# Attention with head groups outside and token halves inside, token operands streamed

## What was changed

A set is now numbered n = 2 g + half, with head group g outside. Weights are loaded, summed and split once per group; S1 and S4 get slots of their own, in the room of the first token operands B11 and B21. The token operands of the first half are stored as well, and from set 1 on each product's token operand is loaded from memory into one of four buffers, the former rooms of T2, T3, T4 and T1. Output and normalisation for the feed-forward follow the new order: the first eight tiles of tokens are complete only after unit 29.

```diff
-    SLOT = {"A11": 0, "S1": 0, "A12": 1, "S4": 1, "A22": 2, "S2": 3, "S3": 4}
+    SLOT = {"A11": 0, "A12": 1, "A22": 2, "S2": 3, "S3": 4, "S1": 5, "S4": 6}
...
-        if name == "S1":
-            act.wait_ge(self.q_done, self.products("P1", 1, n))
+        if g:
+            self.await_slot(act, name, g)
+        elif name == "S1":
+            act.wait_ge(self.q_done, self.products("P1", 1, 0))
+            operands.await_first_stored(act)
         elif name == "S4":
-            act.wait_ge(self.q_done, self.products("P2", 1, n))
...
+            act.wait_ge(self.q_done, self.products("P2", 1, 0))
+            operands.await_first_stored(act)
...
+    def store_first(self, sp, names, stored):
+        for name in names:
             for part in (HI, LO):
...
+                sp.dma_start(self.scratch[0, STREAMED.index(name), part, :, :, :], self.operand(name)[part].bitcast(F32)).then_inc(stored, 16)
+
+    def await_first_stored(self, eng):
+        eng.wait_ge(self.step_stored[0], 32 * 4 + 32 * 2)
+
+    BUFFERS = ("T2", "T3", "T4", "T1")
...
+    def load(self, sp, weights, n, j):
+        m, slot = self.streamed(n, STREAMED[j])
+        if m < 4:
+            user, visit = {"T2": "P6", "T3": "P7", "T4": "P4", "T1": "P5"}[self.BUFFERS[slot]], 0
+            sp.wait_ge(self.blocks_stored, 16 * 6 + 32 * 5)
+        else:
+            user, visit = CHAIN[(m - 4) % len(CHAIN)], 1 + (m - 4) // len(CHAIN)
+        sp.wait_ge(weights.q_done, weights.products(user, 1, visit))
+        for part in (HI, LO):
+            sp.dma_start(self.operand(self.BUFFERS[slot])[part].bitcast(F32), self.scratch[n % 2, j, part, :, :, :]).then_inc(self.loaded[slot], 16)
...
+            keys_and_values(0)
+            operands.store_first(sp, ("B11", "B21"), operands.step_stored[0])
+            for u in range(UNITS):
+                n, q = u // 2, u % 2
                 if q == 0:
...
+                    if n % 2 == 0:
+                        weights.load_wo(sp, wo_g, n // 2)
+                    elif n + 1 < SETS:
+                        weights.load(sp, wq_g, (n + 1) // 2)
+                    keys_and_values(u + 1)
+                    if n == 0:
+                        operands.store_first(sp, ("T2", "T3", "T4", "T1", "B22"), operands.blocks_stored)
+                        stream(1, 0, 1)
+                    stream(n + 1, 2, 3)
+                else:
+                    stream(n + 1, 4)
+                    if u + 1 < UNITS:
+                        keys_and_values(u + 1)
+                    stream(n + 1, 5, 6)
+                    stream(n + 2, 0, 1)
...
+                if q == 0 and n + 1 == SETS:
+                    pool.wait_ge(q_read, read("C21", 1, n))
+                    for j in range(8):
+                        if j == 4:
+                            pool.wait_ge(q_read, read("C12", 1, n))
+                        feed.ln.power(pool, j)
+                        feed.apply(pool, 0, j)
...
+                else:
+                    final_statistics(4, 8)
...
+                if n + 2 == SETS:
+                    final_statistics(0, 4)
```

More of the change, by code:

```diff
@@ L149, in build @@
     v_scr = nc.dram_tensor("v_scratch", [PAIRS, P, 4, KV_HEADS * HEAD], F32, kind="Internal").ap()
-    op_scr = nc.dram_tensor("operand_scratch", [len(TOKEN_OPERANDS), 2, P, 2, PAIR], F32, kind="Internal").ap()
+    op_scr = nc.dram_tensor("operand_scratch", [2, len(CHAIN), 2, P, 2, PAIR], F32, kind="Internal").ap()
     with whole:
@@ L160, in build @@
         kv_w = split("kv_w", [P, KV_PIECES, KV_PIECE])
-        weights = QueryWeights(sem, sb, kv_w, whole)
+        weights = QueryWeights(sem, sb, kv_w, h3, whole)
         operands = TokenOperands(sem, h3, op_scr)
@@ L216, with __init__ @@
 FACTORS = {"P1": ("A11", "B11"), "P2": ("A12", "B21"), "P3": ("S4", "B22"), "P4": ("A22", "T4"), "P5": ("S1", "T1"), "P6": ("S2", "T2"), "P7": ("S3", "T3")}
-OPERAND_LOADS = (("B11", "T2"), ("B21", "T3", "T4"), ("T1", "B22"))
-TOKEN_OPERANDS = sum(OPERAND_LOADS, ())
+CHAIN = ("P1", "P6", "P2", "P7", "P4", "P5", "P3")
+STREAMED = tuple(FACTORS[name][1] for name in CHAIN)
 class QueryWeights:
-    SLOT = {"A11": 0, "S1": 0, "A12": 1, "S4": 1, "A22": 2, "S2": 3, "S3": 4}
+    SLOT = {"A11": 0, "A12": 1, "A22": 2, "S2": 3, "S3": 4, "S1": 5, "S4": 6}
+    USED_BY = {a: name for name, (a, _) in FACTORS.items()}
     ROOM = {"A11": (0, 0), "A12": (0, 1), "A21": (1, 0), "A22": (1, 1), "S1": (1, 1), "S3": (1, 0), "S2": (0, 0), "S4": (0, 1)}
-    def __init__(self, sem, sb, kv_w, stack):
+    def __init__(self, sem, sb, kv_w, h3, stack):
         self.raw = sb("w_raw", [P, KC, HID], F32, stack)
@@ L233, in __init__ @@
         self.slots = [[w[:, n * HID:(n + 1) * HID].rearrange("p (k n) -> p k n", k=2) for w in whole] for n in range(5)]
+        self.slots += [[w[:, c:c + 1, 0:PAIR].rearrange("p a (k n) -> p (a k) n", k=2) for w in h3] for c in (0, 2)]
         self.raw_loaded = sem("raw_loaded")
@@ L245, in operand, with count, await_slot @@
         return self.slots[self.SLOT[name]]
-    def count(self, name, n):
+    def count(self, name, g):
         order = GIVEN if name in GIVEN else MADE
-        return len(order) * n + order.index(name) + 1
+        return len(order) * g + order.index(name) + 1
     def await_operand(self, pe, name, n):
-        pe.wait_ge(self.given_lo if name in GIVEN else self.made_lo, self.count(name, n))
+        pe.wait_ge(self.given_lo if name in GIVEN else self.made_lo, self.count(name, n // 2))
+    def await_slot(self, act, name, g):
+        act.wait_ge(self.q_done, self.products(self.USED_BY[name], 1, 2 * g - 1))
@@ L254, in products @@
     def products(self, name, i, n):
         return len(PRODUCTS) * n + PRODUCTS[name, i]
[L257 to L270, removed]
+    def load(self, sp, wq_g, g):
+        if g:
+            sp.wait_ge(self.wo_lo, GROUP * g)
+            sp.wait_ge(self.q_read, 8 * (2 * g - 1) + 4)
+        sp.dma_start(self.raw[:, :, :], wq_g[g, :, :, :]).then_inc(self.raw_loaded, 16)
+    def load_wo(self, sp, wo_g, g):
+        sp.wait_ge(self.made_lo, self.count("S4", g))
+        sp.wait_ge(self.q_read, 8 * 2 * g + 4)
+        sp.dma_start(self.raw[:, :, :], wo_g[g, :, :, :]).then_inc(self.raw_loaded, 16)
@@ L271, in given_hi_part, with given_lo_part, made_hi_part @@
+    def given_hi_part(self, act, name, g):
+        act.wait_ge(self.raw_loaded, 32 * g + 16)
+        if g:
+            self.await_slot(act, name, g)
         hi_part(act, [w[:, :, :] for w in self.operand(name)], self.block(name)).then_inc(self.given_hi, 1)
-    def given_lo_part(self, dve, name, n):
-        dve.wait_ge(self.given_hi, self.count(name, n))
+    def given_lo_part(self, dve, name, g):
+        dve.wait_ge(self.given_hi, self.count(name, g))
         lo_part(dve, [w[:, :, :] for w in self.operand(name)], self.block(name)).then_inc(self.given_lo, 1)
-    def made_hi_part(self, act, name, n):
-        act.wait_ge(self.made, 4 * n + {"S1": 1, "S3": 2, "S2": 3, "S4": 4}[name])
-        if name == "S1":
-            act.wait_ge(self.q_done, self.products("P1", 1, n))
+    def made_hi_part(self, act, name, g, operands):
+        act.wait_ge(self.made, 4 * g + {"S1": 1, "S3": 2, "S2": 3, "S4": 4}[name])
+        if g:
+            self.await_slot(act, name, g)
+        elif name == "S1":
+            act.wait_ge(self.q_done, self.products("P1", 1, 0))
+            operands.await_first_stored(act)
@@ L281, in made_hi_part @@
         elif name == "S4":
-            act.wait_ge(self.q_done, self.products("P2", 1, n))
-        elif n:
-            act.wait_ge(self.q_done, self.products("P7", 1, n - 1))
+            act.wait_ge(self.q_done, self.products("P2", 1, 0))
+            operands.await_first_stored(act)
         hi_part(act, [w[:, :, :] for w in self.operand(name)], self.block(name)).then_inc(self.made_hi, 1)
@@ L319, in __init__ @@
         self.blocks_stored = sem("op_blocks_stored")
-        self.loaded = [sem(f"op_loaded{n}") for n in range(len(OPERAND_LOADS))]
+        self.loaded = [sem(f"op_loaded{n}") for n in range(4)]
         self.links = 0
@@ L386, in store_step @@
         for part in (HI, LO):
-            sp.dma_start(self.scratch[TOKEN_OPERANDS.index(name), part, :, j // 4, :], self.out[j % 2][part][:, :].bitcast(F32)).then_inc(self.step_stored[j % 2], 16)
+            sp.dma_start(self.scratch[1, STREAMED.index(name), part, :, j // 4, :], self.out[j % 2][part][:, :].bitcast(F32)).then_inc(self.step_stored[j % 2], 16)
     def store_blocks(self, sp):
@@ L393, in store_blocks, with streamed, in_place, await_loaded @@
                 src = self.h3[part][:, 2 * k:2 * k + 2, (2 + column) * PAIR:(3 + column) * PAIR].bitcast(F32)
-                sp.dma_start(self.scratch[TOKEN_OPERANDS.index(name), part, :, :, :], src).then_inc(self.blocks_stored, 16)
-    def load(self, sp, n):
-        for name in OPERAND_LOADS[n]:
```

(118 more changed lines are left out.)

## The program it belongs to

```python
q = (hidden_states @ Wq.T).reshape(b, s, H, D).transpose(0, 2, 1, 3)      # H = 32, D = 128
...
k = jnp.repeat(k, n_rep, axis=1)                                          # 8 K/V heads, groups of 4
v = jnp.repeat(v, n_rep, axis=1)
scores = jnp.einsum('bhqd,bhkd->bhqk', q, k) * scale
scores = jnp.where(causal, scores, jnp.asarray(-1000000000.0, scores.dtype))
attn = jax.nn.softmax(scores, axis=-1)
out = jnp.einsum('bhqk,bhkd->bhqd', attn, v)
out = out.transpose(0, 2, 1, 3).reshape(b, s, H * D)
return out @ Wo.T
```

## Where the time went without the edit

| what | value |
|---|---|
| span of the profiled execution | 1622.7 us |
| time, median of three runs | 1623.81 us |
| TensorE busy | 1607.1 us (99%) |
| VectorE, ScalarE, GpSimd busy | 1177.5, 940.8, 829.7 us |
| memory traffic | 115.00 MB, mean 71 GB/s |
| GpSimd, low parts of weights (L73, kv_w_lo) | 163.5 us in 128 |
| loads of w_raw from wq and from wo | 16 and 16, 1024 KB each, 4.8 us to landing |
| fastest slices of the operand reload (680 to 800 us) | 405 to 410 GB/s |
| granted clock of TensorE | 0.999 |

### One profiled run, no edit

The page is one execution under the profiler, slowest core; times in us unless marked ns, Lnnn a source line. Parts: engine busy times, 40 slices in busy tenths (PEclk is TensorE's granted clock), DMA queues, the critical chain, the costliest instruction groups (busy, mean ns, idle before and its releaser), DMA issues.

```text
span 1622.7 us, 26460 instructions
## 1 busy us (share of the span) xinstructions
PE 1607.1 (99%) x8270; PEld 1355.4 (84%) x8270; DVE 1177.5 (73%) x3036; ACT 940.8 (58%) x2512; POOL 829.7 (51%) x1243
## 2 busy tenths in 40 slices
PE   8999999999999999999999999999999999999999
PEld 7887877888888888888888888888888888888887
DVE  7985657677677776776776777767767688788676
ACT  4887566575566656665765666566657443435332
POOL 6852014463464454534634645545446497718752
PEclk9999999999999999999999999999999999999999
DMA  5014662112111121143111111111211111112221
GB/s 176 21 34 144 252 233 92 40 53 66 39 40 53 40 66 39 53 173 114 52 64 42 40 53 39 66 40 53 66 40 27 59 54 64 40 33 92 65 65 53
DMA packets 62491, 115.00 MB, mean 71 GB/s; under 512 B 5584, under 2 KB 25040, under 8 KB 58256
## 3 DMA queue, kind: packets, MB, share of 16 engines
q1 hardware_dynamic: 62352, 113.30, 21.1%
HBM read 84.97 MB, written 28.31 MB: 70 GB/s over the span
## 4 chain that ended last, share of the span: by engine, by line
PE 92%; DVE 3%; ACT 2%; issue 1%; POOL 0%; DMA 0%; SPq 0%; DVEq 0%; ACTq 0%; POOLq 0%
PE ps_q L1982 21%; PE ps_q L1920 19%; PE f_ps_r L2469 11%; PE ps_o L1962 8%; PE f_ps_y L2493 7%; PE ps_s L1938 5%; PE ps_s L1950 5%; PE ps_s L1936 3%; PE kv_banks L1330 2%; PE kv_banks L823 2%; PE kv_banks L1314 2%; PE f_ps_r L2453 1%; PE kv_banks L1321 1%; PE kv_banks L1046 1%; PE kv_banks L1039 1%
## 5 line engine op out<-in xcount | busy, mean ns | idle before, releaser
L1982 PE MATMUL ps_q<-kv_w_hi,o_hi 128*128 128x512 f32 x512 | 202.2, 395 | 0.7 <-issue 0.7
L1982 PE MATMUL ps_q<-kv_w_lo,o_hi 128*128 128x512 f32 x512 | 199.7, 390 | 0.0
L1982 PE MATMUL ps_q<-kv_w_hi,o_lo 128*128 128x512 f32 x512 | 199.6, 390 | 0.0
L73 POOL TENSOR_TENSOR kv_w_lo<-w_raw,kv_w_hi 128x512 fp32r<-128x512 f32 x128 | 163.5, 1296 | 55.2 <-ACT kv_w_hi L68 55.2
L1920 PE MATMUL ps_q<-h_hi,kv_w_hi 128*128 128x512 f32 x448 | 180.0, 402 | 0.0
L1920 PE MATMUL ps_q<-h_lo,kv_w_hi 128*128 128x512 f32 x448 | 175.1, 391 | 0.0
L1920 PE MATMUL ps_q<-h_hi,kv_w_lo 128*128 128x512 f32 x448 | 174.9, 390 | 0.0
L1728 DVE TENSOR_TENSOR x<-ps_q,x 128x512 f32<-128x512 f32 x128 | 88.1, 688 | 96.1 <-PE ps_q L1982 96.0
L1532 ACT ACTIVATE prob<-prob,neg_max 128x128 f32<-128x128 f32 x256 | 100.4, 392 | 92.3 <-DVE neg_max L1698 92.3
L68 ACT ACTIVATE kv_w_hi<-w_raw 128x512 fp32r<-128x512 f32 (+1 forms) x240 | 126.8, 567 | 44.1 <-POOL w_raw L299 42.0
L1474 POOL TENSOR_SCALAR prob<-prob,inv_sum 128x128 f32<-128x128 f32 x256 | 95.3, 372 | 107.1 <-DVE inv_sum L1703 106.9
(11 more groups left out here) (247 smaller groups left out, 4805.0 us busy)
## 6 DMA issues: line engine op xcount, KB each, us to landing
w_raw<-in_wq_g SPq DMA_DIRECT2D x16, 1024.0 KB, 4.8
w_raw<-in_wo_g SPq DMA_DIRECT2D x16, 1024.0 KB, 4.8
k_raw<-k_scratch SPq DMA_DIRECT2D x32, 256.0 KB, 3.4
v_raw<-v_scratch SPq DMA_DIRECT2D x32, 256.0 KB, 3.8
f_gate_raw<-in_gate_c SPq DMA_DIRECT2D x10, 512.0 KB, 4.9
f_up_raw<-in_up_c SPq DMA_DIRECT2D x10, 512.0 KB, 3.6
f_down_raw<-in_down_c SPq DMA_DIRECT2D x10, 512.0 KB, 4.0
x<-in_x SPq DMA_DIRECT2D x16, 256.0 KB, 3.1
```

What stands on the lines that cost most here:

```text
L73: return dve.tensor_tensor(parts[LO], src, parts[HI].bitcast(F32), ALU.subtract)
L1982: done = pe.matmul(ps_q[:, half, :], o[b][i][:, half, h, :], wo[j][:, h, :], start=(h == 0 and m == 0), stop=(h == GROUP - 1 and m == 2))
```

## Timing with the edit

The edit cost 1.0% of the run time.

The changed kernel takes 1640.6 us, median of four runs (1639.27 to 1641.64), against 1623.82 us: 16.8 us more, ratio 1.0103, interval 1.0088 to 1.0117.

The account below looks back on a forecast made before the run. TensorE was taken to bound the changed stage, busy for all of the 63 us. The sum was 1623.8 + 4.5 (entry wait) + 0.5 (later stores) + 5 (end) = 1634 us, range 1628 to 1641.

Parts of the forecast that it names:

- the two edges: Entry and end of the attention, where a TensorE delay is never won back: 4.5 and 0.5 us, then 5 us.
- The middle gives nothing back: 30 units from 287.68 to 1240.22 us: nothing back, as halved weight splits relieve engines that nobody waits for.
- the stream costs nothing: Added streaming, some 7 MB per set of about 63 us, should not hurt; slots come free early enough.
- The entry: S1's split waits for stores of B11 and B21; last piece before first scores moves from 253.87 to near 258.5: 4.5 us.
- the later stores: At the entry, the five further operand stores should end just in time for set 1; 0.5 us allowed.
- The last unit: Four VectorE statistics of about 1.16 us before its scores start its softmax 4.7 us later; 5 us counted at the end.
- The unit before it: Unit 30, within the 30 units from 287.68 to 1240.22 us: nothing expected back, no delay counted.
- GpSimd before normalising: At the end, GpSimd must scale the statistics' tiles before it can normalise; counted within the 5 us.

## Afterwards

### Why the time came out near the top of the range

The forecast was 1634 us, 10 us slower, with a range of 1628 to 1641; the kernel takes 1640.6 us, 16.8 slower. The direction and the two edges were right; the size missed by 6.6 us, of which 3.3 lie in the first unit of the attention and 3.3 in the last but one.

The attention runs 32 units one after another, each a head group with two sequences. The main cause of the measured outcome is that the change put new work ahead of TensorE in the first unit and in the last two, in a kernel in which TensorE has no slack. With the four stores of the first two token operands alone moved some 55 us earlier the kernel took 1632.2 us, 8.4 less; with the eight statistics of the feed-forward's normalisation alone moved into gaps of VectorE it took 1633.24 us, 7.4 less; with both moves it took 1624.43 us, the time before (1623.9) within what can be measured.

**The middle gives nothing back and the stream costs nothing: right.** The forecast held that the other engines have time to spare there (28 to 52% of it in the rows before) and that the token operands now loaded during the attention cost nothing. The 29 units between the edges take 926.97 us instead of 927.37. GpSimd has 126 us less to do and memory traffic nearly doubles, and TensorE does its 342 matmuls per 63 us in both kernels; none of its waits ends with a load. The Trainium skill, in "Perfetto Trace Analysis", section "Identifying the Most-Contended Engine", says that the busy share of matmuls is not a good measure of how close a kernel is to the roofline, because matmuls are pipelined. The trace shows the pipelining: matmuls of 0.39 us start every 0.227 us. That TensorE is full follows from the start times and the chain of waits, not from its 99%.

**The entry, put at 4.5 us for the wait and 0.5 for the later stores: mechanism right, size wrong.** At the entry ScalarE splits a sum of weights, S1, and this split now waits until the first two token operands are stored; the keys and the first queries stand behind it. That was forecast, and it measured 8.3 us. The four stores were put at 300 to 400 GB/s and a landing near 255 us. They were issued between 247.95 and 251.6 us behind two loads. The rate was there (379 to 440 GB/s from 250.0 to 254.8 us), but the 2 us before it were slower and the last data came at 15 to 26 GB/s, so that the last store landed at 257.44: the first scores are 6.4 us later, not 4.5. The other 1.9 us were not in the sum: TensorE comes back from that wait at a granted clock of 0.50. With the wait filled by 26 matmuls that are of no use the clock stays at 1.00, and TensorE's work from the first scores to the second unit takes 32.67 us instead of 34.76. The stores of five more operands behind the first four cost nothing: with the first four early and these in place, the second unit starts at 287.68 us, as before.

**The last unit, put at 5 us: the place right, the size in part by luck.** The forecast had four statistics on VectorE hold back the softmax by 4.7 us, and GpSimd scale their tiles before it can normalise. Four statistics of 1.08 us do stand there, the softmax starts 4.4 us later in the unit, and the unit takes 39.45 us instead of 34.32, 5.1 more. But some 0.8 us of that are a lower granted clock after a wait of TensorE, which was not in the sum: with the wait at the entry filled the last unit has the same waits (1.30 and 2.51 us, here 1.30 and 2.46), the clock stays at 1.00, and it takes 38.64 us, 4.3 more than before.

**The unit before it, put at nothing: missed.** The diff has the statistics in two places, four tiles at the end of unit 30 and four at the end of unit 29 (the units are numbered 0 to 31). Only the first were counted. The others stand ahead of the softmax of unit 30 in just the same way, and that unit takes 28.51 us instead of 25.17: 3.3 us that were left out of the sum, by a step of the forecast that read only half of the diff.

**GpSimd before normalising: on the path, its share open.** In the last unit of the changed kernel GpSimd waits for the last four statistics, scales their tiles until 1261 us and only then normalises, and TensorE's longest wait there, 2.46 us, ends with it. With the statistics in gaps and GpSimd's programme unchanged this wait is gone, and the last two units take 60.28 us against 59.49 before. So the scaling costs 0.8 us at most when its statistics come early. How much of the 5.1 us is VectorE's delay and how much GpSimd's behind it was not separated by a run.

### What to carry to other kernels

In this kernel one engine is full almost from start to end: 126 us less work on GpSimd brought nothing that shows in the time (-0.4 us in 29 units), and the 8.3 us lost at the entry were still there at the end. A change to such a kernel is judged by the first and last units, where nothing else fills a wait. For each new wait and each new instruction in a fixed programme, ask what stands behind it in the same engine's order: here a split that was not needed at once held up the keys and queries. Read every place in the diff where moved work lands: here two places of the same kind cost 3.3 and 5.1 us.

### What the runs showed of the hardware that was not expected

A wait of TensorE cost more than its length: after 6.4 us without a matmul the granted clock was 0.50 from 261.2 to 264 us and 0.87 on average up to 268.7 (0.50 until 265 us, 1.00 from 266), about 2 us on top of the wait.

The same did not happen each time after a shorter wait. In the last unit TensorE waits 2.5 us for GpSimd in the changed kernel, in the one with the first four stores early and in the one with the filled entry. In the first the mean clock that follows is 0.73 from 1266 to 1271 us (0.50 until 1268), in the second 0.72 and 0.69 in the next 5.8 us; in the third it is 1.00 throughout, and its last two units are 0.8 us shorter than in the first. What decides between them was not tried.

The four stores of 2.1 MB took 9.5 us from the first issue to the last landing (247.95 to 257.44 us), while the reload in the old kernel moved data at 405 to 410 GB/s, which would have been some 5 us. The stores moved at such a rate too, 379 to 440 GB/s, but only from 250.0 to 254.8 us; from 255.6 to 257.2 us it was 15 to 26 GB/s. What holds the last data back is not shown.
